# Attention: a third bank for the exponentials' scores, one bank for output sums and turns, maxima turned behind the second piece

## What was changed

The scores of the exponentials get three banks instead of two, so that a piece waits for the exponential three pieces back. The transposed outputs and maxima no longer have a bank of their own: they are written into the bank of the output sums. So the transposing of maxima waits for the copy of the sums out of that bank, and weighing waits until the maxima are split (`top_ready`) and the transposed output is normalised (`o_done`). The transposing of the next unit's maxima moves, in TensorE's order, from ahead of the unit's first pieces to behind piece 1, and in VectorE's order the split of them moves from ahead of the first sweep's reduction to behind it. No arithmetic is added or removed.

```diff
-    TURN_AT, WEIGH_AT = 5, {9: (0, 1, 2, 3)}
+    TOPS_AT, TURN_AT, WEIGH_AT = 1, 5, {9: (0, 1, 2, 3)}
+    TR = 3
...
-        ps_t = net.ps(f"{tag}_ps_t", [P, 2, S], F32, ctx)
+        ps_t = net.ps(f"{tag}_ps_t", [P, TR, S], F32, ctx)
         ps_v = net.ps(f"{tag}_ps_v", [P, S], F32, ctx)
-        ps_o = net.ps(f"{tag}_ps_o", [P, TB, P], F32, ctx)
+        ps_o = ps_v[:, :].rearrange("p (t q) -> p t q", t=TB)
         ps_top = ps_o[0:GR * TB, 0, :]
...
-                    if not (first and n < 2):
-                        pe.wait_ge(exped, u * UN + n - 1)
-                    bank = ps_t[:, n % 2, :]
+                    if n >= TR:
+                        pe.wait_ge(exped, u * UN + n - TR + 1)
+                    elif n == 0 and not first:
+                        pe.wait_ge(exped, u * UN)
+                    bank = ps_t[:, n % TR, :]
...
                     pe.wait_ge(m_reduced, u * SW + SW)
                     if not first:
-                        pe.wait_ge(o_done, u - 3)
+                        pe.wait_ge(oT_ready, u - 2)
                     pe.transpose(ps_top, ...)
...
-                def weigh_values(u, j, kb, first):
+                def weigh_values(u, j, kb, first, tops):
                     if kb == 0:
                         pe.wait_ge(probs_ready, u + 1)
                         pe.wait_ge(v_ready, u + 1)
+                        if tops:
+                            pe.wait_ge(top_ready, u + 3)
                         if not first:
                             pe.wait_ge(oT_ready, u)
+                            pe.wait_ge(o_done, u)
...
-                    if tops:
-                        turn_tops(u + 1, (j + 1) % 4, first_tops)
                     for n in range(UN):
                         if maxima:
                             max_bank(u + 2, (j + 2) % 4, n // 2, n % 2, False)
                         exp_unit(u, j, n, first)
+                        if n == TOPS_AT and tops:
+                            turn_tops(u + 1, (j + 1) % 4, first_tops)
                         if n == TURN_AT and turn:
                             turn_out(u - 2, (j + 2) % 4, tops)
...
                 def unit(u, j, maxima=True, tops=True, turn=True, first_tops=False, first_norm=False):
-                    if tops:
-                        split_tops(u + 1, (j + 1) % 4, first_tops)
                     for n in range(SW):
                         if maxima:
                             reduce(u + 2, (j + 2) % 4, n, False)
+                        if n == 0 and tops:
+                            split_tops(u + 1, (j + 1) % 4, first_tops)
                         if n == 2 and turn:
                             normalise(u - 2, (j + 2) % 4, first_norm)
```

More of the change, by code:

```diff
@@ L1395, in unit @@
                             for kb in WEIGH_AT[n]:
-                                weigh_values(u - 1, (j + 3) % 4, kb, first_weigh)
+                                weigh_values(u - 1, (j + 3) % 4, kb, first_weigh, tops)
                 for u in range(2):
@@ L1403, in _ @@
                 unit(1, 1, turn=False, first_tops=True, first_weigh=True)
-                unit(2, 2, first_tops=True)
+                unit(2, 2)
                 unit(3, 3)
@@ L1414, in _ @@
                 for kb in range(TB):
-                    weigh_values(U - 1, 3, kb, False)
+                    weigh_values(U - 1, 3, kb, False, False)
                 turn_out(U - 1, 3, False)
@@ L1424, in exponentials @@
                         act.wait_ge(t_scored, u * UN + n + 1)
-                        act.activation(probs[j % 2][:, place[unit], :], ps_t[:, n % 2, :], ACT.Exp,
+                        act.activation(probs[j % 2][:, place[unit], :], ps_t[:, n % TR, :], ACT.Exp,
                                        scale=scale).then_inc(exped, 1)
```

## The program it belongs to

```python
q = hidden @ Wq   # B=8, S=512, NH=16, HD=16
k, v = hidden @ Wk, hidden @ Wv   # NKV=4
scores = jnp.einsum('bgrqd,bgkd->bgrqk', qg, k) * SCALE
scores = jnp.where(causal, -big, scores)
attn = jax.nn.softmax(scores, axis=-1)
out = jnp.einsum('bgrqk,bgkd->bgrqd', attn, v)
# layer 3: q and k turned by rotary angles, out * (g_slc + g_swa)
return out @ W_o
```

## The kernel as it stood

| what | value |
|---|---|
| median of 3 runs | 2184.45 us (2182.22 to 2184.87) |
| profiled execution, own time | 2183.09 us |
| its span | 2181.4 us |
| PE busy (PEld) | 1947.4 us, 89% (1579.8 us, 72%) |
| DVE busy | 1507.6 us, 69% |
| ACT busy | 1246.3 us, 57% |
| POOL busy | 663.9 us, 30% |
| 400 to 500 us (first attention): PE, DVE, ACT busy | 99.75, 87.65, 75.53 us |
| 1400 to 1500 us (second attention): PE, DVE, ACT busy | 99.76, 89.06, 74.88 us |

### Profiler output for the unedited kernel

One profiled execution on the slowest core, in us unless ns is written; L12 is line 12 of the kernel. 1 busy time (PEld: TensorE's weight loads), 2 busy tenths in 40 slices (PEclk: granted clock), 3 DMA queues, 4 the chain that ended last, 5 costly groups with the idle time before them and its releaser, 6 DMA issues. The chain is left out here.

```text
span 2181.4 us, 42426 instructions
## 1 busy us (share of the span) xinstructions
PE 1947.4 (89%) x14960; PEld 1579.8 (72%) x14960; DVE 1507.6 (69%) x2931; ACT 1246.3 (57%) x2206; POOL 663.9 (30%) x656
## 2 busy tenths in 40 slices
PE   8898769999878999899995749999875899999997
PEld 7787335555567889899993325555463899999997
DVE  3435658888477766566655768888379677777775
ACT  4344437777534443456553527777430788888884
POOL 2020003333100000478881003333100455555553
PEclk9999979999988999999997969999887899999999
DMA  2000342222042000456655342222033677767784
GB/s 100 1 1 1 92 113 67 66 65 64 9 135 73 20 20 20 97 103 119 100 81 137 87 101 61 65 65 63 7 117 101 218 226 210 233 208 232 214 223 85
DMA packets 172440, 218.13 MB, mean 100 GB/s; under 512 B 33513, under 2 KB 146674, under 8 KB 172162
## 3 DMA queue, kind: packets, MB, share of 16 engines
q1 hardware_dynamic: 141954, 174.70, 25.9%
q0 software_dynamic: 30336, 41.44, 11.7%
HBM read 160.76 MB, written 54.79 MB: 99 GB/s over the span
## 5 line engine op out<-in xcount | busy, mean ns | idle before, releaser
L1425 ACT ACTIVATE L_attn_probs<-L_attn_ps_t 128x512 f32<-128x512 f32 x640 | 347.6, 595 | 64.7 <-PE L_attn_ps_t L1342 61.6
L1287 POOL TENSOR_SCALAR_AFFINE_SELECT L_attn_probs<-L_attn_probs 128x512 f32<-128x512 f32 x256 | 153.3, 634 | 392.1 <-ACT L_attn_probs L1425 392.1
L1342 PE MATMUL L_attn_ps_t<-L_attn_q,L_attn_k 98*128 98x512 bf16 (+3 forms) x1024 | 250.0, 306 | 6.9 <-ACT L_attn_probs L1425 4.3
L1323 PE MATMUL L_attn_ps_m<-L_attn_k,L_attn_q 96*128 96x384 bf16 (+2 forms) x768 | 205.5, 287 | 30.8 <-DMA L_attn_k<-L_k_parts 27.1
L2603 POOL DMA_INDIRECT out<-L_experts_result,L_moe_give x78 | 161.3, 2068 | 208.8 <-DVE L_experts_result L2775 196.9
L2621 PE MATMUL L_experts_ps_y<-L_experts_w_high,L_experts_hT_low 128*128 128x256 f32 x624 | 179.6, 288 | 0.0
L2621 PE MATMUL L_experts_ps_h<-L_experts_xT_high,L_experts_w_low 128*128 128x256 f32 x624 | 177.7, 285 | 0.0
L2622 PE MATMUL L_experts_ps_h<-L_experts_xT_high,L_experts_w_high 128*128 128x256 f32 x624 | 177.4, 284 | 0.0
L2623 PE MATMUL L_experts_ps_h<-L_experts_xT_low,L_experts_w_high 128*128 128x256 f32 x624 | 177.3, 284 | 0.0
L1325 PE MATMUL L_attn_ps_m<-L_attn_k,L_attn_q 124*128 124x128 bf16 x1024 | 176.7, 227 | 0.0
L2623 PE MATMUL L_experts_ps_y<-L_experts_w_low,L_experts_hT_high 128*128 128x256 f32 x624 | 176.4, 283 | 0.0
(11 more groups left out here) (439 smaller groups left out, 5687.7 us busy)
## 6 DMA issues: line engine op xcount, KB each, us to landing
L_staged_w<-L_ffn_w SPq DMA_DIRECT2D x78, 1024.0 KB, 5.6
L_attn_q<-L_q_parts SPq DMA_DIRECT2D x64, 192.0 KB
L_attn_q<-L_q_parts SPq DMA_DIRECT2D x64, 128.0 KB
L_moe_rows<-L_wo_normed SPq DMA_DIRECT2D x16, 512.0 KB, 3.0
L_q_parts<-L_qkv_q_parts SPq DMA_DIRECT2D x32, 192.0 KB, 3.0
L_q_parts<-L_qkv_parts SPq DMA_DIRECT2D x32, 192.0 KB, 3.3
conv_x_channels<-x SPq DMA_DIRECT2D x8, 512.0 KB, 7.8
L_attn_q<-L_q_parts SPq DMA_DIRECT2D x64, 64.0 KB
```

The costliest lines, as they stand in the source:

```text
L1287: return pool.affine_select(out=block, in_=block, compare_op=ALU.is_ge, fill=0.0, base=0, pattern=columns, channel_multiplier=-1)
L1323: pe.matmul(bank[:, at:at + width], q[j][0:TOP_ROW, head, qb * P:(qb + 1) * P], k[j][0:TOP_ROW, 0:width], start=True, stop=True)
L1342: last = pe.matmul(bank[:, at:at + width], k[j][0:TOP_ROW + 2, kb * P:(kb + 1) * P], q[j][0:TOP_ROW + 2, head, kb * P:S], start=True, stop ...
L1425: act.activation(probs[j % 2][:, place[unit], :], ps_t[:, n % 2, :], ACT.Exp, scale=scale).then_inc(exped, 1)
```

## A guess before measuring

A loop of VectorE's three reductions and TensorE's work up to the next first reduction was taken as the bound; 0.57 - 0.12 - 0.16 = +0.29 us a unit, +16 us over about 56 units, gave 2199 us, between 2187 and 2209.

## Measured

The edit hardly moved the run time (+0.40%).

| what | before | after |
|---|---|---|
| median | 2183.79 us (12 runs, 2179.62 to 2188.67) | 2192.0 us (12 runs, 2186.98 to 2195.02) |
| ratio | | 1.0040, 95% interval 1.0031 to 1.0049 |
| span of the profiled execution | 2181.4 us | 2191.4 us |
| PE, DVE, ACT busy, 400 to 500 us | 99.75, 87.65, 75.53 us | 95.85, 83.94, 71.02 us |
| PE, DVE, ACT busy, 1400 to 1500 us | 99.76, 89.06, 74.88 us | 94.99, 84.21, 69.43 us |

A forecast was written before the change was run, and what follows sets the result against it.

The forecast's parts named there:

- a loop: In steady attention, VectorE's three back-to-back reductions (3.61 us), then TensorE's work to the next first reduction (4.43 us), bound the 8.04 us unit.
- The split: Splitting the maxima on VectorE moves from idle time into the stretch of three reductions: the loop grows about 0.57 us a unit.
- The turn off the way: Turning the maxima on TensorE no longer stands ahead of the first sweep: about 0.12 us a unit won.
- The third bank: Between the fifth sweep's load and the weighing, pieces wait less for exponentials: about 0.16 us a unit won.
- The shared bank: Copy, split and normalising should end before their waits; costs little, normalising within 0.3 us of the weighing, closest in second attention.
- The sum: 0.57 - 0.12 - 0.16 = +0.29 us a unit; with about 56 full units in both layers +16 us.

## Review

### Why the kernel became slower, and the forecast came near

The main cause, measured: the split of the maxima on VectorE was moved from idle time ahead of a unit's first reduction into a stretch of three reductions for which TensorE waits. With this alone moved in the kernel before, the time was 2206.19 us, 1.0104 of before (1.0088 to 1.012), and a unit of the first attention took 8.381 us instead of 8.047 (means of 28 distances between ScalarE's copies of the output sums). The rest of the change gave most of that back and took a little more: the changed kernel's median was 2192.0 us against 2183.79.

The steps, one on top of the other. The third column is read from one profile of each kernel (the second one of before and of the changed kernel): in each attention the time from the first product for maxima to the last copy, and the two added up; none of these profiles has a late last unit. The edits touch nothing outside the attentions.

| kernel | ratio to before, 95% | both attentions | step |
|---|---|---|---|
| before | | 552.1 us | |
| the split behind the first reduction | 1.0104 (1.0088 to 1.012) | 574.6 us | +22.5 |
| and the turn behind piece 1 | 1.0011 (0.9998 to 1.0024) | 559.9 us | -14.8 |
| and the turns in the bank of the output sums | 1.0046 (1.0029 to 1.0062) | 565.7 us | +5.9 |
| and a third bank for the scores: the changed kernel | 1.0040 (1.0031 to 1.0049) | 563.2 us | -2.5 |

**What bounds the unit.** The forecast named a loop: three reductions back to back on VectorE, then the fifth sweep, the last pieces, the weighing and the next first sweep on TensorE. It holds. In the first attention the stretch from the first reduction to the fifth sweep's load went from 3.61 to 4.10 us, and the unit from 8.047 to 8.276 us. With the split and the turn moved, two banks for the scores and separate banks for turns and sums, it was 8.276 us as well.

**The split: +0.57 us forecast, +0.49 measured.** It is 4.10 - 3.61. Two short operations took 0.59 us from the first start to the last end; but the next operation begins before that end, so the distance of starts is the measure: with the split and the turn moved alone the split began at 443.49 and the second reduction at 444.00, 0.51 us.

**The turn off the way: -0.12 forecast, -0.10 measured in the first attention, -0.25 in the second** (8.381 to 8.276 and 8.526 to 8.276 us a unit). The forecast had one size for both.

**The third bank: -0.16 us forecast. This step was wrong in its cause.** The 0.16 us came, but from the delay and not from the bank: with the split and the turn moved and two banks, the stretch from the fifth sweep's load to the weighing was 1.00 us instead of 1.16, just as with three. When TensorE is held up by VectorE, ScalarE runs dry (it idled 0.60 us for scores instead of 0.28) and no piece behind the fifth sweep has to wait for an exponential. The changed kernel with two banks took the same 8.276 us a unit. The third bank gains only in the last two units of an attention, which have no sweeps (7.69 to 6.83 us each, -1.7 us an attention): the forecast left those out.

**The shared bank: "costs little, closest in the second attention" forecast, and nothing in the sum.** The place was right, the size was not. It costs nothing in a steady unit of the first attention, but 8.411 against 8.276 us in the second, 0.135 x 28 = +3.8 us, where the gates make normalising later than the weighing would begin. And it costs +0.96 and +1.17 us at the ends of the attentions. That is 5.9 us, more than half of the 11.1 us by which both attentions grew in the end, and with the shared bank the median was 2193.58 us against 2186.67 without.

**The sum.** Forecast +0.29 us x 56 = +16 us. Measured in 28 steady units of each attention: 231.74 - 225.32 = +6.4 and 235.52 - 226.45 = +9.1, in all +15.5 us. That this is so near is luck: without the shared bank, which had no term, it would be +11.7, since the split was smaller and the turn in the second attention larger than forecast. The forecast had no terms for the rest. With the last units (4 x -0.86 = -3.4) and the ends (+0.96 and +1.17) the attentions grew by +14.2 us from first to last copy. The filling of the pipeline, from an attention's first product for maxima to its first copy, became shorter by 2.1 and 1.0 us (31.52 to 29.42 and 30.79 to 29.80), since the first scores no longer stand behind a turn that waits for VectorE. That makes +11.1 us for both attentions.

The whole grew by only 8.2 us (6.8 to 10.7 by the ratio's interval), half of what was forecast. In the second pair of profiles (spans 2180.6 and 2187.2 us) 0.7 us less lie ahead of the first attention, 0.2 more between the two and 3.9 less behind them. The last piece varies nearly as much between two profiles of the same kernel (618.1 and 615.4 us), so the profiles do not settle it. These 3 us stay open.

A page's advice bears on this. The Trainium skill, "Perfetto Trace Analysis", section "Matmul Optimizations", says that all eight PSUM banks should be in use. Both kernels use all eight, and the runs show that what one more bank for a consumer is worth depends on the order of work: in the changed kernel's order the third bank was worth nothing a unit (8.276 with two and with three), in an order where a piece runs ahead of the fifth sweep it was worth 0.46 us a unit in the first attention and 0.16 in the second. The same page's section "Optimization Strategy" says that a gap that comes back in each stretch can mean too few buffers. Here the trace agrees in part: the gap of 0.23 us ahead of the fifth sweep is a wait for its two banks, but banks given to the other scores left it and it grew to 0.41 us.

The experiments also gave a faster version: the changed kernel with the first sweep's halves ahead of piece 0 and piece 8 ahead of the fifth sweep took 2170.62 us, 0.9939 of before (0.9917 to 0.9961). With two banks in that order it took 2195.74 us. So the third bank did prepare something; it had to be spent by reordering.

### What to carry to other kernels

Before moving a small operation of an engine with idle time, look which idle time it lies in: 0.59 us lay in a gap and ended before the next reduction's scores were there, the same operations between reductions that another engine waits for made that stretch 0.49 us longer in every unit. A wait seen beside a loop may vanish as soon as the loop grows, so a buffer meant to remove it must be judged by the timeline after, or by a run with the rest of the change and without the buffer. In this kernel an extra buffer paid in the steady units only once the order of work let an engine run ahead into it, and a bank shared by three kinds of results waits for the slowest of its readers: the layer where a reader had one operation more was the one that paid. A forecast by the steady unit alone leaves out how a pipeline fills and ends: here -3.1, -3.4 and +2.1 us beside +15.5.

### What the runs showed of the hardware

TensorE's granted clock outside the attentions was not the same in every profile, and not even in two profiles of one kernel. The rows are stretches of 60 us behind the first attention, from 60 us after its last copy (us, then busy times, granted clock, DMA share, GB/s). The kernel before:

```profile
639.50:699.50 60.00, 49.02 (x265) 37.91 (x258) 36.51 (x85) 25.21 (x34) 0.00 (x0) 0.84 0.40 115
```

and the one with the move of turn and split alone:

```profile
644.70:704.70 60.00, 49.08 (x289) 39.96 (x282) 39.74 (x93) 26.81 (x37) 0.00 (x0) 0.89 0.41 119
```

The same stretch had 0.84 in the second profile of the kernel before, and 0.87 and 0.84 in the two of the changed kernel. The routing's 32 products of 128x512 in each layer show it best, because they run at the one or the other of the two levels, 1.2 and 2.4 GHz: 1061 or 592 ns each, 6.0 or 3.0 us for all 32. In the first layer the changed kernel's two profiles read (ns at the least, median, at the most):

```profile
L1899 PE MATMUL L_route_ps_wide<-L_moe_x_channels,L_route_w x32: 592/612/1063, 642.0 to 646.3; 128*32 128x512 f32 x32
```

and

```profile
L1899 PE MATMUL L_route_ps_wide<-L_moe_x_channels,L_route_w x32: 600/1061/1062, 641.7 to 647.7; 128*32 128x512 f32 x32
```

The kernel before had a median of 1061 ns in both profiles there, but 642 and 1061 ns in the second layer. So the level at which such a short stretch runs is not fixed by the kernel, and two profiles are too few to tell what a kernel does to it.

It bears on how the kernel with turn and split moved alone is read. From first to last copy its attentions took 11.7 us more than in the second profile of before (6.4 and 5.3), but its span only 5.2 us more (2185.8 against 2180.6), and its median of 2186.67 us is 1.0011 of before (0.9998 to 1.0024). The filling of the two attentions is 4.0 us of the difference, and belongs to the change. Another 4.2 us are the stage between them (701.6 against 705.8 us), which no edit touches; 3.0 us of it are the routing's products at 592 instead of 1061 ns. Ahead of the first attention it was 1.7 us slower.

The clock can also fall at an attention's end. In the first profile of the kernel before it did, and the last weighing but one took 4.46 us instead of 2.36, so that its copy came 2.7 us late:

```profile
1555.00:1558.00 3.00, 3.00 (x16) 0.72 (x18) 0.00 (x0) 1.19 (x3) 1.43 (x3) 0.50 0.00 0
```

against the second profile of the same kernel:

```profile
1555.00:1558.00 3.00, 2.58 (x34) 0.94 (x33) 0.00 (x0) 1.27 (x3) 1.91 (x4) 1.00 0.00 0
```

Before it fell, TensorE had waited for exponentials in the last units, which have no sweeps; but so it had in the second profile, where the clock stayed. The changed kernel had the same (0.50 in 1570 to 1573 us) in the first of its two profiles and not in the second. So a time of a kernel like this one carries some microseconds that hang on the clock in stages which a change never touches, and a difference of 0.1% should be read by the timeline of the changed stage as well as by the whole.
